# A two-layer attention and expert kernel: the second layer's values, key search and counts put at other places

**Profiler page.** One profiled execution on the slowest core, in us unless ns is written; L12 is line 12 of the kernel. 1 busy time (PEld: TensorE's weight loads), 2 busy tenths in 40 slices (PEclk: granted clock), 3 DMA queues, 4 the chain that ended last, 5 costly groups with the idle time before them and its releaser, 6 DMA issues.

```text
span 852.8 us, 16181 instructions
## 1 busy us (share of the span) xinstructions
PE 797.1 (93%) x5509; PEld 686.6 (81%) x5510; DVE 363.5 (43%) x937; ACT 332.4 (39%) x883; POOL 394.9 (46%) x482
## 2 busy tenths in 40 slices
PE   5789998799999999999995889999998999999997
PEld 5669987599999999999984878998775777777775
DVE  4658887554111111111114578777474222222227
ACT  2346664343333333333331326666441333333331
POOL 4421113666777777777733101111104666667610
PEclk9999998799999999999996989999999999999999
DMA  7901114566777777777727900100101112122228
GB/s 229 330 2 36 35 51 152 163 150 193 213 207 208 205 205 202 200 202 198 195 51 240 328 2 13 49 22 27 44 13 27 56 63 62 62 64 68 75 79 267
DMA packets 60133, 106.35 MB, mean 125 GB/s; under 512 B 9292, under 2 KB 49823, under 8 KB 55079
## 3 DMA queue, kind: packets, MB, share of 16 engines
q0 software_dynamic: 21312, 66.55, 28.8%
q1 hardware_dynamic: 38039, 38.79, 14.0%
q10 hardware_dynamic: 720, 0.17, 0.2%
HBM read 86.82 MB, written 18.67 MB: 124 GB/s over the span
## 4 chain that ended last, share of the span: by engine, by line
PE 84%; DVE 7%; DMA 5%; issue 2%; ACT 1%; POOL 0%; SPq 0%; DVEq 0%; POOLq 0%; ACTq 0%
PE PS L1826 17%; PE PS L1835 16%; PE PS L1910 13%; PE PS L1929 7%; PE PS L1659 7%; PE PS L1643 4%; PE PS L1679 4%; PE PS L1567 3%; PE PS L1617 3%; PE PS L1544 2%; DMA arena<-parts 2%; PE PS L1920 2%; PE PS L1901 1%; DMA X<-in_x_dram 1%; PE PS L1815 1%
## 5 line engine op out<-in xcount | busy, mean ns | idle before, releaser
L793 ACT ACTIVATE arena<-PS,arena 128x128 f32<-128x128 f32 x312 | 89.1, 369 | 175.9 <-PE PS L1826 175.8
L1826 PEld LDWEIGHTS PS<-arena,W 128*128 128x128 f32 x1248 | 147.0, 194 | 4.2 <-ACT arena L781 2.1
L1910 PE MATMUL PS<-W 128*128 (+1 forms) x440 | 148.8, 460 | 0.9 <-ACT W L821 0.9
L1826 PE MATMUL PS<-arena,W 128*128 128x128 f32 x1248 | 147.8, 277 | 1.5 <-ACT arena L781 1.4
L1835 PE MATMUL PS<-W,arena 128*128 x624 | 141.2, 379 | 0.7 <-DVE arena L1410 0.7
L1835 PEld LDWEIGHTS PS<-W,arena 128*128 128x128 f32 x624 | 115.9, 191 | 15.2 <-issue 1.1
L430 POOL TENSOR_SCALAR small<-small 128x1 f32<-128x1 f32 (+1 forms) x48 | 10.6, 221 | 229.0 <-DVE small L1041 185.3
L1410 DVE TENSOR_TENSOR arena<-PS,AW 128x256 f32<-128x256 f32 x39 | 16.6, 425 | 210.0 <-PE PS L1835 198.7
L1910 PEld LDWEIGHTS PS<-W 128*128 128x128 f32 x440 | 79.0, 190 | 28.4 <-ACT W L821 1.4
L453 POOL DMA_INDIRECT share<-shares,row_of x78 | 73.9, 947 | 23.6 <-issue 23.6
L1929 PE MATMUL PS<-W 128*128 (+1 forms) x330 | 82.0, 385 | 0.7 <-ACT W L830 0.6
(11 more groups left out here) (293 smaller groups left out, 1133.9 us busy)
## 6 DMA issues: line engine op xcount, KB each, us to landing
W<-in_L_ffn_w_dram SPq DMA_DIRECT2D x8, 1024.0 KB, 12.2
rows<-XN SPq DMA_DIRECT2D x32, 128.0 KB, 1.7
arena<-parts SPq DMA_DIRECT2D x16, 256.0 KB, 4.1
W<-in_L_ffn_w_gate_dram SPq DMA_DIRECT2D x8, 352.0 KB, 7.8
W<-in_L_ffn_w_up_dram SPq DMA_DIRECT2D x8, 352.0 KB, 8.1
X<-in_x_dram SPq DMA_DIRECT2D x4, 512.0 KB, 9.9
sums<-X SPq DMA_DIRECT2D x4, 512.0 KB, 3.0
X<-sums SPq DMA_DIRECT2D x4, 512.0 KB, 5.6
```

What stands on the lines that cost most here:

```text
L793: last = nc.scalar.activation(FB["HT"][:, u, 4 * s + c], PS[:, 2 * u + s, c * P:(c + 1) * P], ACT.Gelu, bias=BC[:, u, 4 * s + c:4 * s + c ...
L1826: last = nc.tensor.matmul(PS[:, 2 * u + s, c * P:(c + 1) * P], W1S[q][:, k, (4 * s + c) * P:(4 * s + c + 1) * P], FB["XT"][:, u, k], start ...
L1910: last = nc.tensor.matmul(PS[:, 2 * u + s, 0:F1], FS["XT"][:, u, k], W1a[:, bass.ds(ex * WG1 + (s * KC + k) * F1, F1)], start=k == 0, stop ...
```

**Old kernel.**

| what | value |
|---|---|
| median of 3 runs (lowest, highest) | 854.57 us (854.48, 857.22) |
| the profiled execution | 854.77 us, its span 852.8 us |
| busy in the span | PE 93%, PEld 81%, DVE 43%, ACT 39%, POOL 46% |
| chain that ended last, share of the span | PE 84%, DVE 7%, DMA 5% |
| TensorE's granted clock, 455 to 465 us / 500 to 505 us / 515 us on | 0.50 / 0.50 / 1.00 |
| PE busy, 455 to 460 us / 495 to 500 us | 0.60 us / 2.19 us of 5.00 |
| VectorE in the second layer's tile loop, busy, 520 to 530 us | 8.04 us of 10.00 |
| PE in the same stretch | 9.88 us of 10.00 |

**Computes.**

```python
def _L1_xattn_ref(q, kv, Wq, Wkv, Wc):
    ...
    qp = jnp.einsum('bld,ed->ble', q, Wq)
    scores = jnp.einsum('bld,bmd->blm', qp, kv)
    idx = jnp.argmax(scores, axis=-1)
    mem = jnp.take_along_axis(kv, idx[..., None], axis=1)
    mkv = jnp.einsum('bld,ed->ble', mem, Wkv)
    mk, mv = jnp.split(mkv, 2, axis=-1)
    ...
    attn = jax.nn.softmax(logits, axis=-1)
    out = jnp.einsum('bhlm,bmd->bhld', attn, mv)
    ...
x = x + jnp.tanh(g_xattn[0]) * _L0_xattn_ref(_layernorm(x, axis=-1), ctx_1024, ...)
x = x + jnp.tanh(g_ffn[0]) * _L0_ffn_ref(_layernorm(x, axis=-1), ...)
x = x + jnp.tanh(g_xattn[1]) * _L1_xattn_ref(_layernorm(x, axis=-1), ctx_1024, ...)
x = x + jnp.tanh(g_ffn[1]) * _L1_ffn_ref(_layernorm(x, axis=-1), ...)
```

**Change tried.** In the second layer `values(0)` and `values(1)` both run right behind `keys`, ahead of the first pair; the second batch's context copy gets a place of its own (`CR_late`), and ScalarE copies its values out of PSUM (`keep_values`), which `turn(1)` waits for. `choose` is split in `find_best` (max, index) and `add_best` (one-hots); the first quarter's moves from pair step 4 to 5; `scores(0)` waits for three searches in place of four. The fourth search and the second batch's counts are put into tile steps 0 to 4, and `tally(1)` in front of `attend(3, 0)`. `tally(0)` moves from step 8 to 7.

```diff
         q_places = [take(4 * P) for _ in range(5)]
+        V_part = take(P)
...
               for places in ([W[:, 4 * P * p:4 * P * (p + 1)] for p in range(NPAIR)], q_places)]
-        ctx_raw = take(NB * D)[0:NK].rearrange("p (b d) -> p b d", b=NB)
+        ctx_at = take(NB * D)
+        ctx_raw = ctx_at[0:NK].rearrange("p (b d) -> p b d", b=NB)
         Xt = X[:, :].rearrange("p (t d) -> p t d", t=NT)
+        V_full = ctx_at
+        CR_late = arena[:, 0:2 * HK].rearrange("p (k n) -> p k n", k=KC)
...
             if L and b:
-                return 7, 6
+                return 7, 1
...
+        def part_col(L, b, f):
...
+            return 2 * P if L and b else f * P
...
+        def count_place(b):
...
+            return (6, 304) if b else (1, P)
...
+        def match_bank(n):
...
+            return (2, 5, 2, 7)[n]
...
             def repeat_context(b):
...
-                reach(act, a["v_ready"], b)
+                if L == 0:
+                    reach(act, a["v_ready"], b)
...
                     act.wait_ge(U["ctx_copied"], 1)
+                to = CR_late if L and b else CR
                 for k in range(KC):
-                    last = nc.scalar.activation(CR[:, k].rearrange("p (h m) -> p h m", h=HH),
+                    last = nc.scalar.activation(to[:, k].rearrange("p (h m) -> p h m", h=HH),
...
+            def keep_values():
...
+                act.wait_ge(a["v_ready"], 2)
+                nc.scalar.activation(V_full, PS[:, 7], ACT.Copy)
+                rows = ROWS[JT - 1]
+                nc.scalar.activation(V_part[0:rows], PS[0:rows, 1, 2 * P:3 * P], ACT.Copy).then_inc(a["v_kept"], 1)
...
             repeat_context(0)
+            if L:
+                repeat_context(1)
+                keep_values()
...
                     keep_q(p - 1)
-                if p == 3:
+                if L == 0 and p == 3:
...
             def build_values(b):
...
-                dve.wait_ge(a["v_ready"], b + 1)
+                if L and b:
+                    dve.wait_ge(a["v_kept"], 1)
+                else:
+                    dve.wait_ge(a["v_ready"], b + 1)
...
                     rows = ROWS[JT - 1]
+                    whole = V_full if L and b else PS[:, full]
+                    rest = V_part[0:rows] if L and b else PS[0:rows, part, f * P:(f + 1) * P]
                     nc.vector.tensor_tensor(V[:, b, f, 0:4, :, 0:HD],
-                                            PS[:, full].rearrange("p (j h d) -> p j h d", j=4, h=HH),
+                                            whole.rearrange("p (j h d) -> p j h d", j=4, h=HH),
...
                     nc.vector.tensor_tensor(V[0:rows, b, f, 4, :, 0:HD],
-                                            PS[0:rows, part, f * P:(f + 1) * P].rearrange("p (h d) -> p h d", h=HH),
+                                            rest.rearrange("p (h d) -> p h d", h=HH),
...
-            def choose(n):
...
-                b, g = n // 2, n % 2
-                sc = PS[:, 5 if g else 2, 0:4 * NK].rearrange("p (t m) -> p t m", t=4)
+            def find_best(n):
...
+                sc = PS[:, match_bank(n), 0:4 * NK].rearrange("p (t m) -> p t m", t=4)
...
+            def add_best(n):
...
+                b, g = n // 2, n % 2
...
             def count(b):
...
-                at = v_banks(1, b, 0)[1]
+                at, col = count_place(b)
                 dve.wait_ge(a["c_ready"], b + 1)
-                own.done(nc.vector.tensor_copy(CNT, PS[:, at, P:P + JT]))
-                own.done(nc.vector.tensor_scalar(used[:, b], PS[:, at, P + 8:P + 8 + NK][:, None, :].to_broadcast([P, HH, NK]),
+                own.done(nc.vector.tensor_copy(CNT, PS[:, at, col:col + JT]))
+                own.done(nc.vector.tensor_scalar(used[:, b], PS[:, at, col + 8:col + 8 + NK][:, None, :].to_broadcast([P, HH, NK]),
...
                     build_values(p // 4)
-                if L and p == 4:
-                    choose(0)
+                if L and p == 5:
+                    find_best(0)
+                    add_best(0)
             if L:
-                choose(1)
+                find_best(1)
+                add_best(1)
                 spread(0)
-                choose(2)
+                find_best(2)
...
                 build_values(0)
-                choose(3)
-                spread(1)
+                add_best(2)
...
             def soften(i):
...
                     add_attended(i - 2)
+                if L and i == 4:
+                    dve.wait_ge(a["o_ready"], i)
+                    count(1)
...
                 if L and i == 0:
-                    count(1)
+                    find_best(3)
+                if L and i == 1:
+                    add_best(3)
+                if L and i == 2:
+                    spread(1)
+                if L and i == 4:
...
                         for k in range(KC):
+                            col = part_col(L, b, f) if j == 4 else j * P
                             last = nc.tensor.matmul(
-                                PS[0:ROWS[j], part if j == 4 else full, f * P if j == 4 else j * P:
-                                   (f * P if j == 4 else j * P) + P],
-                                CR[:, k, j * P:j * P + ROWS[j]], AW[:, k, 2 * D + f * P:2 * D + (f + 1) * P],
+                                PS[0:ROWS[j], part if j == 4 else full, col:col + P],
+                                (CR_late if L and b else CR)[:, k, j * P:j * P + ROWS[j]], AW[:, k, 2 * D + f * P:2 * D + (f + 1) * P],
...
             def turn(p):
...
                 pe.wait_ge(a["ln_done"], p + 1)
+                if L and p == 1:
+                    pe.wait_ge(a["v_kept"], 1)
...
                 if p % 2 == 0:
-                    reach(pe, a["s77_used"], n - 1)
+                    if n == 2:
+                        pe.wait_ge(a["s77_used"], 1)
...
                     for f in range(2):
-                        last = nc.tensor.matmul(PS[:, 5 if n % 2 else 2, at:at + NK],
+                        last = nc.tensor.matmul(PS[:, match_bank(n), at:at + NK],
...
             def tally(b):
...
-                at = v_banks(1, b, 0)[1]
+                at, col = count_place(b)
...
                 for j in range(JT):
-                    nc.tensor.matmul(PS[:, at, P + j:P + j + 1], SR[:, j * P:(j + 1) * P], onec[:],
+                    nc.tensor.matmul(PS[:, at, col + j:col + j + 1], SR[:, j * P:(j + 1) * P], onec[:],
                                      start=True, stop=True)
-                nc.tensor.matmul(PS[:, at, P + 8:P + 8 + NK], R_1, SQ[:, b], start=True,
+                nc.tensor.matmul(PS[:, at, col + 8:col + 8 + NK], R_1, SQ[:, b], start=True,
...
             def scores(i):
...
                     if L:
-                        pe.wait_ge(a["s77_used"], 4)
+                        pe.wait_ge(a["s77_used"], 3)
...
                     reach(pe, a["o_done"], i)
-                    pe.wait_ge(a["v_built"], 2 if L else (b + 1) * nh)
+                    pe.wait_ge(a["v_built"], (b + 1) * nh)
+                    if L and i == 3:
+                        tally(1)
...
             def turn_o(i):
...
+                if L and i == 0:
+                    pe.wait_ge(a["s77_used"], 4)
...
             keys()
+            if L:
+                values(0)
+                values(1)
...
                     turn(p)
-                if p == 1:
+                if L == 0 and p == 1:
...
                     values(1)
-                if L and p == 8:
+                if L and p == 7:
...
                     scores(i)
-                if L and i == 0:
...
-                    values(1)
-                    tally(1)
...
```

More of the change, by code:

```diff
@@ L280, in program @@
                   "o_ready o_done o_t y_ready x_added ln2_done row_t turned_copied "
-                  + ("s77 s77_used counted c_ready cnt_bias" if L else "xb_added"), str(L))
+                  + ("v_kept s77 s77_used counted c_ready cnt_bias" if L else "xb_added"), str(L))
              for L in range(2)]
-        R = [sems("onehot totals exp_in exp_out routed places_set tiles_set "
+        R = [sems("onehot totals exp_in exp_out places_set "
                   "rows_known shares_set "
-                  + ("" if L else "w1_rows sums_read"), str(L)) for L in range(2)]
+                  + ("routed tiles_set" if L else "w1_rows sums_read"), str(L)) for L in range(2)]
         E = [sems("gathered_0 gathered_1 xs_t xt_copied h_ready h_act yt_ready "
```

**Outcome.** Run time went down by 1.0%.

The kernel takes 847.04 us (median of 4 runs, 842.87 to 848.97), against 854.93 us of the kernel before: ratio 0.9896, 95% interval 0.9855 to 0.9937. Compared once more later, six runs gave 846.22 us against 857.21 us: 0.9871 (0.9837 to 0.9905).

What follows compares the result with a forecast made beforehand. TensorE's path from the second layer's first pair into the nearly always busy tile loop was taken as the bound: 14.9 us leave it, 3.4 us come back, 11.5 us net, giving 843.0 us (839.5 to 847.0).

Steps and rivals of the forecast that it cites:

- The first search: Ahead of the sixth turn: moved behind the sixth norm, it ends a 2.42 us wait and 1.5 us of low clock.
- The fourth search: Ahead of the first scores: it no longer stands before them, so TensorE's 3.40 us wait for it goes.
- The first batch's values: After the first pair: 3.75 us of TensorE work moves into the idle time before the first pair.
- The second batch's values: After the first scores: 3.81 us of TensorE work leaves the path for the idle time before the first pair.
- What was to be given back: Around the second turn and in tile steps 0 to 4: costs of 1.4 us and 2 us, 3.4 us together.
- values that outlast the wait: Before the second turn: at the lower clock both batches' values need 7.6 us against 6.17 us idle, costing 1.4 us.
- VectorE's overfull steps: Tile steps 0 to 4: about 6 us more VectorE work, with about 2 us in ten to spare, costs 2 us.
- The way to slower: Pair steps: TensorE cools in short waits, eight steps at half clock lose 17 us, ending at 860 us; chance 0.03.

**Why the prediction was right, and where it was not.**

The forecast was 843.0 us (839.5 to 847.0), faster. The direction was right; the measured 847.04 us stands at the upper end of the range, a gain of 7.9 us where 11.5 were summed, and 11.0 us when compared again.

**The main cause.** TensorE's path to the second layer's first scores lost two waits for VectorE's key searches. The first search stood ahead of the sixth norm and held up the sixth turn for 2.42 us; the fourth stood ahead of the first scores and held them up for 3.40 us. With both searches put back into the kernel after, and all else left at its new place, the whole took 851.44 us against 854.28 us of the kernel before (ratio 0.997), where the full change gave ratios of 0.9896 and 0.9871. The first search put back alone left a ratio of 0.9929, the fourth alone 0.9924 (0.9881 in a first, shorter comparison). Taken alone the two overlap with the full change in their intervals; both together do not (0.9947 to 0.9993, against 0.9855 to 0.9937). In the traces the stretch from the second layer's first norm to its first expert turn took 143.03 us before, 132.77 us after and 138.98 us with both searches back: by these traces 6.21 us of 10.26 belong to the searches and 4.05 us to the moved values and counts.

**The first search: right, 3.9 us summed (2.42 us of wait and 1.5 us of low clock behind it).** Moved alone in the kernel before, it brought the first scores 3.97 us forward, and the whole to a ratio of 0.9942. The share of the clock is not fixed: put back alone into the kernel after, the search brought back a 2.43 us wait, but the queries behind it took 1.89 us, where 3.03 had followed the wait before, and that stretch grew by 2.75 us.

**The fourth search: right, 3.40 us summed.** Put back ahead of the first scores it delayed them by 3.23 us and lengthened the stretch by 3.55 us. In the loop it is free, as the prediction held of the first steps: the second scores wait 3.29 us for the first soften, and the second soften waits for those scores, with the search in front of it or not.

**The first batch's values: right in the sum, 3.75 us taken and 3.28 us found** at the first match, where the third norm became the next limit. Put back alone into the kernel after they took 2.39 us, and the first scores came 1.28 us later. The other 2.0 us of the 3.28 fit the low clock at which the kernel before had run there: 3.96 us for the same matmuls, and 1.12 us in place of 0.66 for the turn ahead of them. That early work by itself holds the clock high for the pair steps did not show: the kernel before with 40 thrown-away matmuls in the same wait ran its values at the low clock (4.02 us) and was as long as without them (ratio 0.9996).

**The second batch's values: the step that failed.** The prediction took their 3.81 us behind the first scores as work on the path. They stood in a wait: the second scores need the first soften, for which TensorE waits 3.29 us in the kernel after, with nothing else to do. From the first to the third scores it took 12.24 us before (42.03 to 54.27) and 10.91 us after (31.29 to 42.20), 1.33 us less. But the second batch's tally alone had taken 1.39 us there (505.98 to 507.37 us), and it came back in tile step 3, so that the values gave about nothing in place of 3.81. When 20 matmuls of the same size were put back there, thrown away, the stretch did not grow but shrank, from 132.77 to 131.04 us, because TensorE kept its full clock: the next scores took 0.54 us and not 0.90. From the first to the third scores it then took 9.25 us, against 10.91 and 10.29 in two traces of the kernel after, so that the work is worth 1.0 to 1.7 us. The change had swapped a filled wait for an empty one with a low clock behind it.

**What was to be given back: too much.** Summed were 1.4 us for values that outlast the wait and 2 us for VectorE's overfull steps. The values ended at 462.95 us and the second turn started 4.91 us after the first norm, as before (4.90): nothing. In the loop TensorE's gain went from 12.07 us at the third scores to 10.82 at the sixth, behind the tally's 1.3 us, and to 10.26 at the first expert turn: 0.5 us beside the tally, in place of 2, and the one wait of TensorE for VectorE there was 0.40 us. So of the 14.9 us summed some 4.2 us were too much, 3.9 of them in the second batch's values, and 2.9 us too much were given back (0.5 in place of 3.4). The errors mostly cancel, so that the traced stretch is 10.26 us shorter, against 11.5; that the sum came so near is partly luck.

**The way to slower: not met.** The prediction feared that TensorE would run all pair steps at the half clock. In one trace of the kernel after, every group of queries took 1.89 to 1.94 us; in the second, one took 3.30 us, at the low clock, and the others 1.89 to 1.94.

**Why the first comparison showed less than the trace.** In the profiled execution 1.70 us were lost in the first layer, ahead of everything that the change does, and 0.76 us behind the first expert turn. In a second trace of the same kernel the first norm came at 458.53 us, as before the change (458.55), with the stretch at 132.86 us. Over the eleven traces of this case, whose first layers do the same work, the first norm came between 455.23 and 462.10 us. The whole time of either kernel spreads over some 6 us between runs, so that a part of 3 us can be missed in four of them: the fourth search put back gave 845.93 us at first and 849.16 us when run again.

**Not settled.** How long the low clock lasts behind the 3.29 us wait. With the first batch's values put back it lasted past 507 us and the stretch was 5.01 us longer, with only 1.28 us of that ahead of the loop. That those 3.7 us belong to the edit is not shown, and the whole time, a ratio of 0.9894, does not have them. Nor is it settled when early work holds the clock: with 20 early matmuls the values behind the second turn took 2.39 us, with 40 thrown-away ones 4.02 us.

**What to carry to other kernels.**

Before work is counted as taken off the path, look at what the engine would do there without it: if the next instruction waits for another engine anyway, the work was free, and taking it out may cost the clock. Moves in the order of an engine that looks idle, such as one search put behind one norm, can be worth more than moved matmuls: ask of each wait which instruction of the releasing engine stood ahead of the one waited for. Compare stretches of the trace between fixed events as well as whole times where the kernel spreads by more than the part in question.

**What the runs showed of the hardware.**

More work made a stretch faster: 20 discarded matmuls in a 3.29 us wait held the granted clock at 1.00, where it had been 0.54 from 495.5 to 501 us, and saved 1.73 us. In a second trace of the kernel without that work the low clock behind the wait was shorter; against that trace the work saved 1.0 us (9.25 us from the first to the third scores, against 10.29).

The clock did not follow one length of wait. A wait of 2.42 us was followed by queries at 3.03 us (low clock), one of 2.43 us in another kernel by queries at 1.89 us (full clock), and in a third the clock fell to 0.50 behind two turns with waits of 0.69 and 1.02 us ahead of them. The granted clock showed its two levels, 1.2 and 2.4 GHz, as 0.50 and 1.00. The Trainium skill, "TensorE: Matmul & The Clock Gate", Part 1 (the HAM clock gate), says that the default is throttled and activity releases it, and that the point of the change shifts between runs of one kernel; the traces agree. On the first point, the kernel before started its first turn, behind a wait of 6.17 us, at 0.50. On the second, the first match of the kernel after came 10.22 us after the first norm in one execution, with a granted clock of 1.00 from the second turn on, and 10.97 us in the next, at 0.79 from 463.73 to 471.73 us.
